# Splitting the first unit's row maxima in two, and moving the second unit's selection into the main loop

## What was changed

The query tiles of the first unit are cut in two halves of four. The fine maxima of tiles 0 to 3 (11 of 38) are found before the loop, joined, split, transposed and sent with the window maxima of these tiles; the loop begins on them. The other 27 are found between the first 13 banks of the loop, and their rows are waited for at bank 17, the first after the compressed bank of query group 2. The compressed maxima, block scores and selection of unit 1 move from the stretch before the loop into the loop of unit 0, ahead of (and beside) unit 1's window maxima, and the selection takes its steps by a pace of its own. The layout of the maxima changes so that one transpose covers one query tile with all parts (four or eight transposes of 128x16, two DMAs, in place of two transposes of 128x64 and four DMAs). The order of the DMA queue follows.

```diff
 
-
+MAX_PARTS = ((0, QT), (0, QT // 2), (QT // 2, QT))
+LAST_FINE = max(i for i, e in enumerate(A_FINE) if e[0] < QT // 2)
+SECOND_PART = LAST_BANK[1] + 2
+
+
+SEL_PACE_SECOND = [2, 2, 1, 3, 4, 4, 4, 3, 1]
 TOTAL_AT = 14
 TURN_AT, TURN_APART, AHEAD, AHEAD_FIRST = 18, 7, 9, 5
 EARLY = 3
@@ -672,35 +677,50 @@
 
 
     v, w = r + 1, r + 2
-    compressed = [(0.65, "comp", w, c) for c in range(4)] + [(1.7, "imp", w, 0)] if w < UA else []
+
+    def compressed(u):
+        return [(0.65, "comp", u, c) for c in range(4)] + [(1.7, "imp", u, 0)] if u < UA else []
+
+    def windows(u, paced):
+        return [(0.62 + 0.16 * paced * SEL_PACE_SECOND[1 + i], "win", u, i) for i in range(QT)] if u < UA else []
+
+    turn_bias, turn_max1 = lambda u: (0, "turn bias", u, 0), lambda u: (0, "turn max1", u, 0)
     if r == -2:
-        return compressed
-    windows = [(0.62, "win", v, i) for i in range(QT)] if v < UA else []
+        return compressed(0)
     if r == -1:
-
-        out = (windows[:EARLY] + [(0, "turn bias", v, 0), (0, "turn max1", v, 0)] + windows[EARLY:] + compressed)
+        out = windows(0, 0)
+        out = out[:EARLY] + [turn_bias(0), turn_max1(0)] + out[EARLY:]
+    elif r == 0:
+        out = compressed(1) + windows(1, 1) + [(2, "turn bias", 1, 0)] + compressed(2) + [turn_max1(1)]
     else:
-        out = windows + compressed
+        out = windows(v, 0) + compressed(w)
     if v < UA:
         for i, (_, _, ng, _, n) in enumerate(A_FINE):
 
-            steps = sum(SEL_PACE[1 + i:2 + i])
+            steps = sum(SEL_PACE[1 + i:2 + i]) if r >= 0 else 0
             out.append((0.125 + ng * n / 960 + 0.16 * steps + (0.6 if i == len(A_FINE) - 1 else 0), "fine", v, i))
-            if i == TURN_AT and w < UA:
-                out.append((0, "turn bias", w, 0))
-            if i == TURN_AT + TURN_APART and w < UA:
-                out.append((0, "turn max1", w, 0))
+            if i == TURN_AT and w < UA and r >= 0:
+                out.append(turn_bias(w))
+            if i == TURN_AT + TURN_APART and w < UA and r >= 0:
+                out.append(turn_max1(w))
     return out
 
 
 def stream_plan():
 
 
-    plan = [(-1, tag, u, i) for r in (-2, -1) for _, tag, u, i in ring_round(r)] + [(-1, "turn max2", 0, 0)]
+    first = ring_round(-2) + ring_round(-1)
+    cut = [e[1:] for e in first].index(("fine", 0, LAST_FINE)) + 1
+    plan = [(-1, tag, u, i) for _, tag, u, i in first[:cut]] + [(-1, "turn max2", 0, 1)]
+    rest, done = first[cut:], 0.0
+    for weight, tag, u, i in rest:
+        plan.append((int(done / sum(e[0] for e in rest) * (SECOND_PART - 4)), tag, u, i))
+        done += weight
+    plan.append((SECOND_PART - 3, "turn max2", 0, 2))
     for r in range(UA):
         items = ring_round(r)
         total = sum(e[0] for e in items)
-        lo = NBANK * r - AHEAD if r else -AHEAD_FIRST
+        lo = NBANK * r - AHEAD if r else SECOND_PART - 4
         done, pos = 0.0, lo
         for weight, tag, u, i in items:
             pos = max(-1, lo + int(done / total * (NBANK * (r + 1) - AHEAD - lo)))
...
         mxc = m.sb("A_max_comp", [P, GA, QT])
-        mx = m.sb("A_max", [P, 2, GA, QT])
-        mx2 = m.sb("A_max2", [P, GA, QT])
+        mx = m.sb("A_max", [P, QT, 2, GA])
+        mx2 = m.sb("A_max2", [P, QT, GA])
         mxcs = m.sb("A_maxsplit_comp", [P, 2, GA * QT], BF16)
-        mxs = m.sb("A_maxsplit", [P, 2, 2 * GA * QT], BF16)
+        mxs = m.sb("A_maxsplit", [P, QT, 2, 2, GA], BF16)
         imax = m.sb("A_impmax", [P, QT])
         esum = m.sb("A_expsum", [P, QT])
...
+
+        def max_rows(u, part):
+
+            return 32 if part == 1 else 64 + 32 * u
+
+        def max_step(u, part, name):
+
+            return fmax.at(0 if part == 1 else u + 1, name)
...
 
 
-                    load_unit(sp, I, S, A, u, lambda n: sp.wait_ge(s_st, NBANK * (u - 2) + 1 + 2 * n) if u >= 2 else None)
+                    load_unit(sp, I, S, A, u, lambda n: sp.wait_ge(s_st, NBANK * (u - 2) + 1 + n * (2 if u > 2 else 1)) if u >= 2 else None)
 
...
 
-                def fine_and_window_max(v):
-                    sp.wait_ge(s_xf, turn_at["turn max2", v])
-                    for i, z in enumerate((1, 0)):
-                        for s in range(2):
-                            sp.dma_start(Q[v % NBUF][R_MAX + s:R_MAX + s + 1, z].rearrange("r g (t q) -> r (g t) q", q=P),
-                                         mT2[GA * QT * i:GA * QT * (i + 1), s, :]).then_inc(s_m2, 16)
-
-
-                sp.wait_ge(s_clear, 3)
-                load_c(1)
+                def fine_and_window_max(v, part):
+                    lo, hi = MAX_PARTS[part]
+                    sp.wait_ge(s_xf, turn_at["turn max2", v, part])
+                    for s in range(2):
+                        sp.dma_start(Q[v % NBUF][R_MAX + s:R_MAX + s + 1].rearrange("r z g n -> r (z g) n")[:, :, P * lo:P * hi],
+                                     mT2[2 * GA * s:2 * GA * (s + 1), P * lo:P * hi]).then_inc(s_m2, 16)
+
+
                 bias_rows(0)
                 comp_max_rows(0)
                 for U in units[1:]:
                     key_rows(sp, I, U, s_kr)
+                sp.wait_ge(s_clear, 3)
+                load_c(1)
+                fine_and_window_max(0, 1)
                 sp.wait_ge(s_clear, 4)
                 sp.wait_ge(s_kr, 16 * 2 * (NBUF - 1))
                 load_f(1)
                 sp.wait_ge(s_clear, 6)
                 load_c(2)
-                fine_and_window_max(0)
-                bias_rows(1)
-                comp_max_rows(1)
+                fine_and_window_max(0, 2)
                 for u in range(UA):
                     if u + 2 < UA:
                         load_f(u + 2)
+                        if u == 0:
+                            bias_rows(1)
+                            comp_max_rows(1)
                         bias_rows(u + 2)
                     if u + 3 < UA:
...
                         for t in range(QT):
                             last = nc.tensor.transpose(turned[0:NBLK, P * t:P * t + P], bias[:, t, :], identb[:])
+                    elif tag == "turn max1":
+                        te.wait_ge(sel.sem, sel.at(u, "clo"))
+                        for s in range(2):
+                            last = nc.tensor.transpose(turned[0:GA * QT, P * s:P * s + P], mxcs[:, s, :], identb[:])
                     else:
-                        src, n = (mxcs, GA * QT) if tag == "turn max1" else (mxs, 2 * GA * QT)
-                        if tag == "turn max1":
-                            te.wait_ge(sel.sem, sel.at(u, "clo"))
-                        else:
-                            te.wait_ge(fmax.sem, fmax.at(u, "lo"))
-                        for s in range(2):
-                            last = nc.tensor.transpose(turned[0:n, P * s:P * s + P], src[:, s, :], identb[:])
+                        te.wait_ge(fmax.sem, max_step(u, i, "lo"))
+                        for t in range(*MAX_PARTS[i]):
+                            last = nc.tensor.transpose(turned[0:4 * GA, P * t:P * t + P],
+                                                       mxs[:, t].rearrange("p s z g -> p (s z g)"), identb[:])
                     last.then_inc(s_x, 1)
 
...
                         if k == 1:
-                            te.wait_ge(s_m2, 64 * (u + 1))
+                            te.wait_ge(s_m2, max_rows(u, 0 if u else 1))
+                        if u == 0 and k == SECOND_PART:
+                            te.wait_ge(s_m2, max_rows(0, 2))
                         scores(u, k)
...
@@ -1231,17 +1269,20 @@
                                                             scalar=-1.0, in1=mxcs[:, 0, :], op0=ALU.mult, op1=ALU.subtract)
                     op.then_inc(sel.sem, 1)
 
-                def split_max(v):
-
-                    ve.wait_ge(s_rf, read_at["fine", v, len(A_FINE) - 1])
-                    nc.vector.tensor_tensor(mx[:, 1], mx[:, 1], mx2[:], ALU.max).then_inc(fmax.sem, 1)
-                    ve.wait_ge(fmax.sem, fmax.at(v, "join"))
+                def split_max(v, part, last):
+
+                    lo, hi = MAX_PARTS[part]
+                    ve.wait_ge(s_rf, read_at["fine", v, last])
+                    nc.vector.tensor_tensor(mx[:, lo:hi, 0], mx[:, lo:hi, 0], mx2[:, lo:hi], ALU.max).then_inc(fmax.sem, 1)
+                    ve.wait_ge(fmax.sem, max_step(v, part, "join"))
                     if v:
-                        ve.wait_ge(s_x, turn_at["turn max2", v - 1])
-                    flat = mx[:].rearrange("p b g t -> p (b g t)")
-                    nc.vector.tensor_scalar(mxs[:, 0, :], flat, -1.0, None, ALU.mult).then_inc(fmax.sem, 1)
-                    ve.wait_ge(fmax.sem, fmax.at(v, "hi"))
-                    nc.vector.scalar_tensor_tensor(out=mxs[:, 1, :], in0=flat, scalar=-1.0, in1=mxs[:, 0, :],
+                        ve.wait_ge(s_x, turn_at["turn max2", v - 1, 0 if v > 1 else 2])
+                    flat = "p t z g -> p t (z g)"
+                    src = mx[:, lo:hi].rearrange(flat)
```

(60 more changed lines are left out.)

## What the kernel has to compute

```python
x = x + _L0_attn_a_ref(_layernorm(x, axis=-1), ...)
...
csim = jnp.where(cmask, csim, NEG)                       # compressed branch
c_out = einsum(softmax(csim), cv)
imp = csim[..., 1:].mean(axis=2)
...
imp = jax.nn.softmax(imp, -1)[..., 1:]
sel_vals, sel_idx = jax.lax.top_k(imp, NSEL)             # selection: 8 blocks of 16 keys
...
f_out = softmax(rq @ selected and own key blocks) @ v    # fine branch
s_out = softmax(rq @ keys of a window) @ v               # window branch
out = gates[..., 0:1] * c_out + gates[..., 1:2] * f_out + gates[..., 2:3] * s_out
```

## Baseline

| | before |
|---|---|
| median of 3 runs | 805.99 us (800.0 to 807.61) |
| the profiled execution | 807.67 us |
| its span on the slowest core (core 1) | 806.2 us |
| spans of the 8 cores | 794.8 to 806.2 us |
| TensorE busy | 674.2 us (84%) |
| VectorE busy | 511.8 us (63%) |
| ScalarE busy | 393.8 us (49%) |
| GpSimd busy | 112.2 us (14%) |

### One profiled run, no edit

The page is one execution under the profiler, slowest core; times in us unless marked ns, Lnnn a source line. Parts: engine busy times, 40 slices in busy tenths (PEclk is TensorE's granted clock), DMA queues, the critical chain, the costliest instruction groups (busy, mean ns, idle before and its releaser), DMA issues. The chain is left out here.

```text
span 806.2 us, 19858 instructions; the slowest of 8 cores (794.8 to 806.2 us)
## 1 busy us (share of the span) xinstructions
PE 674.2 (84%) x6504; PEld 342.9 (43%) x6504; DVE 511.8 (63%) x1142; ACT 393.8 (49%) x715; POOL 112.2 (14%) x216
## 2 busy tenths in 40 slices
PE   2971457999999999999999999789574789998767
PEld 2431313435444454444544433268432354453246
DVE  3575799777887778787786663154553967763042
ACT  2233401555766666576666678622140055656611
POOL 2154730010210202021020202100100000000000
PEclk9875557889999999999999999889876799999979
DMA  7735440321222332332210000080003202000000
GB/s 187 155 113 129 86 76 15 66 53 20 45 50 52 59 93 57 81 52 51 48 41 4 2 4 2 14 178 6 0 10 85 68 2 60 32 2 2 1 0 27
DMA packets 28226, 40.88 MB, mean 51 GB/s; under 512 B 10161, under 2 KB 20753, under 8 KB 26545
## 3 DMA queue, kind: packets, MB, share of 16 engines
q1 hardware_dynamic: 28065, 39.59, 22.2%
q0 software_dynamic: 64, 0.03, 0.1%
HBM read 29.14 MB, written 5.77 MB: 43 GB/s over the span
## 5 line engine op out<-in xcount | busy, mean ns | idle before, releaser
L1090 ACT ACTIVATE A_probs<-A_psum 128x512 f32<-128x512 f32 x384 | 223.7, 597 | 128.1 <-PE A_psum L997 51.5
L1172 DVE TENSOR_REDUCE A_max<-A_psum 128x1 f32<-128x512 f32 (+3 forms) x304 | 191.1, 655 | 53.7 <-PE A_psum L923 35.5
L918 PE MATMUL A_psum<-K,Q 128*128 128x512 bf16 (+3 forms) x384 | 115.5, 347 | 10.8 <-DVE A_max L1172 9.1
L997 PE MATMUL A_psum<-Q,K 128*128 128x512 bf16 x256 | 98.8, 387 | 0.9
L2246 DVE TENSOR_REDUCE B_max<-B_psum 128x1 f32<-128x512 f32 x128 | 81.2, 685 | 25.6 <-PE B_psum L2094 24.7
L2228 ACT ACTIVATE B_probs<-B_psum 128x512 f32<-128x512 f32 x128 | 72.0, 596 | 46.9 <-PE B_psum L2094 46.1
L1036 PE MATMUL A_psum<-A_probs,Vf 128*32 128x256 f32 x1024 | 82.8, 395 | 0.0
L918 PEld LDWEIGHTS A_psum<-K,Q 128*128 128x128 bf16 x384 | 32.6, 98 | 76.9 <-issue 64.0
L2094 PE MATMUL B_psum<-B_Kb,B_Q 128*128 128x512 bf16 (+3 forms) x128 | 46.1, 361 | 14.4 <-PEq L1739 11.1
L2094 PE MATMUL B_psum<-B_Q,B_Kb 128*128 128x512 bf16 (+3 forms) x128 | 43.0, 343 | 7.3 <-ACT B_probs L2228 4.9
L1168 DVE TENSOR_REDUCE A_max<-A_psum 128x4 f32<-128x512 f32 x64 | 40.5, 680 | 9.2 <-PE A_psum L908 8.5
(11 more groups left out here) (283 smaller groups left out, 1116.6 us busy)
## 6 DMA issues: line engine op xcount, KB each, us to landing
Q<-qd SPq DMA_DIRECT2D x48, 128.0 KB
Q<-A_biasT SPq DMA_DIRECT2D x8, 512.0 KB, 4.5
qd<-p_split SPq DMA_DIRECT2D x4, 768.0 KB, 4.2
Qc<-qd SPq DMA_DIRECT2D x48, 64.0 KB
B_Dk<-in_b_dk SPq DMA_DIRECT2D x8, 384.0 KB
K<-kd SPq DMA_DIRECT2D x48, 48.0 KB
X<-in_x SPq DMA_DIRECT2D x4, 256.0 KB, 4.7
rope_q<-in_rope_q SPq DMA_DIRECT2D x1, 1024.0 KB, 11.6
```

Source lines behind the costliest of these rows:

```text
L918: last = nc.tensor.matmul(o[:, g, :], Q[p][:, 0, g0 + g, P * t:P * t + P], K[p][:, 0, PAD + lo:PAD + lo + n], start=(g == 0), stop=True, s ...
L997: last = nc.tensor.matmul(out, K[p][:, 0, PAD + P * kt:PAD + P * kt + P], Q[p][:, 0, 2 * gp:2 * gp + 2, 2 * P * T:2 * P * (T + 1)], start= ...
L1090: nc.scalar.activation(probs[:, k % NP, :], psum[:, SCORE_BANK + k % 2, :], ACT.Exp, scale=SCALE_A).then_inc(s_p, 1)
L1172: op = nc.vector.reduce_max(dst, src[:, 0:ng * n].rearrange("p (g k) -> p g k", g=ng), AX)
```

## Forecast, written ahead of the run

VectorE was taken to set the pace up to the first exponential, TensorE to limit from 150 us. VectorE's 18.8 us idle, less 4 for the gap and 4 for stalls, left about 10.5 us net: 795.5 us, range 788 to 804.

## Measured

Run time went up by 1.2%.

The change made the kernel slower: 816.69 us against 807.32 us (medians of six runs each), a ratio of 1.0123 with a 95% interval of 1.0099 to 1.0146. On another chip, beside the experiments, the same two kernels gave 1.0209 (1.0137 to 1.0281). Runs in which one die was slowed down in either kernel are left out of the ratios.

A forecast was written before the change was run, and what follows sets the result against it.

The forecast's parts named there:

- An earlier loop: Start of the first attention: its loop begins near 113 instead of 140 us, 27 us earlier.
- Most of that is given back, as work is only moved: First unit: most of the 27 us is lost again, since VectorE must still do all its work.
- The idle 18.8 us are all that overlap can win: 110 to 200 us: VectorE is busy 71.2 of 90 us, so at most the idle 18.8 us can be gained.
- 4 us for the new gap: Start of the first unit's loop: 4 us taken off the gain while the first maxima travel.
- 4 us for stalls: First unit's loop: 4 us taken off the gain for a three-bank ring feeding both engines near their limit.
- TensorE agrees: 110 to 200 us: TensorE's 64 us of work take 79 us at 0.81 of full clock, 11 us less than now.
- The other side: First unit's loop: TensorE stalled by VectorE, clock about 0.65, 64 us become 98, kernel about 813 us; slower by over 1%: 0.11.
- Later units should not change: Units after the first: no change in their time.

## Afterwards

### Why the prediction was wrong

It forecast 795.5 us, and the kernel took 816.7 us: wrong in sign. The main cause of the slowdown is that TensorE, whose one instruction stream serves both the maxima and the main loop, now stands still inside the loop of unit 0 for results that travel through other engines and a DMA, and that VectorE, which gets no new scores meanwhile, runs dry with it. Such a way out and back is called a trip here. TensorE's waits for trips rose from 3.2 to 15.5 us on the slowest core. With every instruction kept and only 3.9 us of such waits left (the first unit's softmax running without its maxima, the second unit with the first one's selection), the kernel took 805.7 us, a ratio of 1.0046 to the kernel before, where the changed kernel on the same chip had 1.0209; the first unit then ended at 196.0 us instead of 206.6.

**An earlier loop: right.** The prediction had the loop start near 113 us, 27 us earlier. It started at 109.8 us, 30.4 us earlier.

**Most of that is given back, as work is only moved: right in direction.** All of it was given back, and 9 us more by the end of the first unit.

**"The idle 18.8 us are all that overlap can win", less 8: the step that failed.** It took VectorE's idle time in the old order as something that an earlier loop would fill. With all trip waits removed but 3.9 us, the loop began at 105.3 us on core 1, and the first unit still ended no earlier than with the old order and the new layout of the maxima (194.5 and 194.3 us; 196.0 and 194.0 as means of the 8 cores). The kernel took 805.73 us, the one with the old order and the new layout 801.54 us. Busy time from 99 to 195 us, core 1: first with the old order and the new layout, then with the new order and nearly no trips waited for, then the changed kernel (columns PE, PEld, DVE, ACT, POOL, clock, DMA share, GB/s):

```profile
99.00:195.00 96.00, 80.80 (x933) 37.82 (x929) 80.81 (x190) 38.36 (x69) 13.46 (x17) 0.88 0.25 49
```

```profile
99.00:195.00 96.00, 81.24 (x953) 38.65 (x952) 79.47 (x193) 38.47 (x70) 13.06 (x16) 0.93 0.29 53
```

```profile
99.00:195.00 96.00, 73.23 (x697) 33.46 (x698) 67.91 (x170) 29.03 (x53) 12.80 (x15) 0.79 0.28 50
```

The first two kernels get the same work done in the same 96 us, with the loop starting 33 us apart. The old order kept VectorE nearly full before the loop (19.07 of 20 us from 100 to 120 us in the kernel before) and TensorE nearly full in it (49.82 of 50 us from 150 to 200 us); mixing the two earlier gained nothing, and left both at some 83%. Why they stay there without trips, whether by the three-bank ring, by the plan's pace or by the granted clock (0.83 from 160 to 170 us on core 1, where the old order with the new layout has 1.00), was not isolated.

**"4 us for the new gap" and "4 us for stalls" of the ring: the largest term is not among them.** The waits for the first unit's max rows and their split were 3.5 + 2.2 = 5.7 us, where the one undivided trip had 1.0 + 2.2 = 3.2 us, and the waits for a maximum did not grow (9.6 us before, 6.0 us after). What the prediction did not see is that the selection of the second unit now has to come back within the same stretch in which its fine maxima begin. That cost waits of 2.9 us for the bias, 1.2 us for ScalarE's copy and 5.7 us for the rows, 9.8 us in all. With the second unit fed the first one's selection, so that it waits for neither bias nor rows, the end of the first unit came at 199.6 us instead of 206.6. The gap term is not cleared by this: with the maxima in two halves but the selection back in its old place, the waits for the halves were 5.4 + 4.2 = 9.6 us, and the kernel was slower too (810.96 us against 800.46 us).

**"TensorE agrees", 64 us of work at 0.81 of full clock: wrong.** That sum assumed a TensorE that never waits. In the changed kernel it was busy 70.8 of the 90 us from 110 to 200 us.

**The other side, about 813 us by a clock of 0.65 in the loop: near in time, wrong in mechanism.** The way there was a TensorE stalled by VectorE and granted 0.65. Measured on core 1, the clock was 1.00 from 120 to 130 us and 0.80 from 150 to 200 us, and over the whole span 0.910 against 0.898 before; the stalls were for trips. Some of a wait's price is paid in clock all the same: it fell to 0.50 (1.2 GHz) in short stretches after the waits, as here behind the 5.7 us for the rows, which ended at 161.19 us:

```profile
162.00:166.00 4.00, 4.00 (x21) 1.69 (x20) 2.46 (x6) 1.11 (x2) 1.39 (x4) 0.50 0.02 4
```

The Trainium skill, "TensorE: Matmul & The Clock Gate", What's actually happening, has the clock set by how busy the engine has been; this stretch agrees, 0.50 behind 5 us without a matmul.

**"Later units should not change": wrong by 2.9 us.** Units 1 to 6 take 0.3 to 0.9 us more each (the third unit 48.5 us instead of 48.0), and the last 0.1 us less. The new layout turns the maxima with eight narrow transposes instead of two wide ones and copies 16x1024 instead of 64x256. Timelines at full clock, before and then after:

```profile
236.40 0.24 PE L942 MATMUL A_psum<-A_identb,A_maxsplit 128*64 128x128 bf16 x1
...
236.47 0.22 PE L942 MATMUL A_psum<-A_identb,A_maxsplit 128*64 128x128 bf16 x1
...
238.55 0.35 ACT L1107 COPY A_maxT<-A_psum 64x256 bf16<-64x256 bf16 x1
```

```profile
245.55 0.61 PE L972 MATMUL A_psum<-A_identb,A_maxsplit 128*16 128x128 bf16 x8
...
248.14 0.98 ACT L1145 COPY A_maxT<-A_psum 16x1024 bf16<-16x1024 bf16 x1
```

TensorE spends 0.61 us where it spent 0.29 (236.40 to 236.69), in a stretch where it is the limit. These 0.3 us account for the 0.3 us of three of the six units and for part of the others' 0.5 to 0.9 us. With the new layout alone, the later units took 2.7 us more in the traces, which timing the whole kernel did not resolve.

### What to carry to other kernels

Work that is moved from ahead of a loop into it takes its round trips along: for each result that leaves an engine and comes back to it, compare the length of the trip with the work of the same instruction stream that lies between sending and first use, and count the rest in full, for every engine fed by that stream. An engine's idle time in a stretch is not yet room to be filled; ask first whether the other engine was full there, since two stretches each filled by a different engine were as good here as one mixed stretch. The Trainium skill says for transfers, in "DMA: Bandwidth & Descriptors", Rules for kernel authors, to issue early and wait late. This case agrees: of the second unit's rows, which took 8.5 us from issue to first use in the changed kernel, TensorE waited 5.7 us, and in the kernel before, where they were sent 8.6 us ahead of their use, nothing.

### What the runs showed of the hardware

On some cores TensorE was granted neither 1.00 nor 0.50 but 0.81 for a while. In the profiled execution of the kernel before, cores 0 to 5 have 0.81 in every window from 150 to 180 us, and cores 6 and 7 have 1.00. One of the windows, core 1 and then core 6:

```profile
160.00:170.00 10.00, 10.00 (x100) 3.85 (x100) 7.20 (x18) 5.25 (x11) 2.62 (x5) 0.81 0.07 21
```

```profile
160.00:170.00 10.00, 10.00 (x93) 4.09 (x91) 7.37 (x14) 6.17 (x11) 1.51 (x5) 1.00 0.26 60
```

Core 1 ends unit 0 at 201.2 us, core 6 at 192.1 us. View: cores of the kernel before, span and mean clock.

```profile
core 1: 806.2 us, clock 0.898
...
core 6: 794.8 us, clock 0.923
```

This state hides part of the change's cost. In the changed kernel's execution cores 0 to 3 had 1.00 and cores 4 to 7 had 0.81 from 120 to 130 us. Between the cores without it unit 0 ends 13.1 us later after the change (means of 193.4 and 206.5 us), between those with it 7.5 us later (201.6 and 209.1 us), and the 8.9 us of core 1 compare a core with it before to one without it after. It also made VectorE's idle time look larger: from 110 to 200 us that was 18.8 us on core 1, the figure that the prediction counted on, and 15.7 us on core 6.

The Trainium skill, "TensorE: Matmul & The Clock Gate", Seeing it yourself, describes such a state as a peak-current limit of 13/16 that acts on a whole die while its cores run dense matmuls. The trace agrees with the size, 0.81, but with neither the reach nor the duration: cores 4 and 5 had it while cores 6 and 7 of the same die had 1.00, and core 1 was back at 1.00 from 190 us on with TensorE as busy as before (9.96 of 10 us from 190 to 200 us).
